# High halves of the first query and key weights by converting DMAs of GpSimd instead of ScalarE, no warm-up products in the preamble

## The diff under test

ScalarE's copies of `wq0` (four of 128x1024) and `wkt0` (two) are gone. Instead GpSimd, once the last piece of the transposed context is there, issues DMAs that read the f32 weights from memory again and write them as f16 into the same high-part buffers. The f32 copies are still loaded by SyncE for the low parts; these now wait for both transfers. The two 128-row blocks of a query half share one semaphore. The two batches of `warm_up` in the preamble are gone.

```diff
             for k in range(KK):
-                sp.dma_start(wq_sb[:, k, 0:QW], wq0[:, k, 0:QW]).then_inc(ld_wq[0][0][k], 16)
+                sp.dma_start(wq_sb[:, k, 0:QW], wq0[:, k, 0:QW]).then_inc(ld_wq[0][0], 16)
...
             def wq_low(l, k, i):
 
-                pool.wait_ge(wq_hi, 4 * l + 2 * i + k + 1)
+                if l == 0:
+                    pool.wait_ge(ld_wq[0][i], 16 * KK)
+                    pool.wait_ge(cast_wq[i], 16)
+                else:
+                    pool.wait_ge(wq_hi, 2 * i + k + 1)
                 low_parts(wq16[k][i][1], wq_part[k][i], wq16[k][i][0]).then_inc(wq_lo_g, 1)
...
             ln_pow(0)
+            pool.wait_ge(ld_ctxT[2], 16)
+            wq_highs = wq_hi_flat.rearrange("p (k n) -> p k n", k=KK)
+            def wkT0_cast(i):
+
+                pool.dma_start(wkT0_16[i][0].rearrange("p (h c) -> p h c", h=H // 2),
+                               wkt0[:, i * H // 2:(i + 1) * H // 2, :]).then_inc(cast_wkT0, 16)
+
+            for i in range(2):
+                pool.dma_start(wq_highs[:, :, i * QW:(i + 1) * QW], wq0[:, :, i * QW:(i + 1) * QW]).then_inc(cast_wq[i], 16)
+                if i == 0:
+                    wkT0_cast(0)
+
             def wkT0_lower(i):
 
-                pool.wait_ge(wkT0_high, i + 1)
+                pool.wait_ge(ld_wkT0[i], 16)
+                pool.wait_ge(cast_wkT0, 16 * (i + 1))
                 low_parts(wkT0_16[i][1], wkT0_part[i], wkT0_16[i][0]).then_inc(wkT0_low, 1)
 
             wq_low(0, 0, 0)
             wkT0_lower(0)
+            wkT0_cast(1)
             for k in range(KK):
                 wq_low(0, k, 1)
...
             pe.wait_ge(consts, 4)
-            warm_up(7, PV_BANKS[0])
 
             stream_T(0, 1)
-            warm_up(7, PV_BANKS[0])
             for i in range(KT):
                 keys(i)
...
             for i in range(KT):
                 square(i)
-                if i in (1, 3):
-                    wq_high(0, (i - 1) // 2, 0)
                 if i == 5:
                     wk_high(1)
-                if i == 6:
-                    wkT0_highs(0)
-                if i == 8:
-                    wq_high(0, 0, 1)
             query_squares(0)
             scaled_high(0)
             square(KT)
-            wq_high(0, 1, 1)
             query_r0(0)
             square(KT + 1)
             key_r0(0)
             for i in range(KT + 2, KT + 4):
                 square(i)
-            wkT0_highs(1)
             folded_high(0)
...
                 if j == 0:
-                    dve.wait_ge(wq_hi, 2)
+                    dve.wait_ge(ld_wq[0][0], 16 * KK)
+                    dve.wait_ge(cast_wq[0], 16)
                     dve.tensor_tensor(wq16[1][0][1], wq_part[1][0], wq16[1][0][0], ALU.subtract).then_inc(wq_lo_v, 1)
```

More of the change, by code:

```diff
@@ L233, in build @@
         ld_ctxT = [sem(f"ld_ctxT{i}") for i in range(3)]
-        ld_wq = [[[sem(f"ld_wq{l}_{i}_{k}") for k in range(KK)] for i in range(2)] for l in range(2)]
+        ld_wq = [[sem(f"ld_wq0_{i}") for i in range(2)], [[sem(f"ld_wq1_{i}_{k}") for k in range(KK)] for i in range(2)]]
         ld_wkT0 = [sem(f"ld_wkT0_{i}") for i in range(2)]
@@ L245, in build @@
         x_ps = sem("x_ps")
-        wkT0_high, wkT0_low = sem("wkT0_high"), sem("wkT0_low")
+        cast_wq, cast_wkT0 = [sem(f"cast_wq{i}") for i in range(2)], sem("cast_wkT0")
+        wkT0_low = sem("wkT0_low")
         wk_hi, wk_lo, ctxT_hi, ctxT_lo = sem("wk_hi"), sem("wk_lo"), sem("ctxT_hi"), sem("ctxT_lo")
@@ L365, in _ @@
             for k in range(KK):
-                sp.dma_start(wq_sb[:, k, QW:], wq0[:, k, QW:]).then_inc(ld_wq[0][1][k], 16)
+                sp.dma_start(wq_sb[:, k, QW:], wq0[:, k, QW:]).then_inc(ld_wq[0][1], 16)
             sp.dma_start(wkT0_part[1].rearrange("p (h c) -> p h c", h=h), wkt0[:, h:, :]).then_inc(ld_wkT0[1], 16)
@@ L1186, in scaled_high @@
                                scale=g3[:, 2:3]).then_inc(qT_hi, 1)
-            def wkT0_highs(i):
-                act.wait_ge(ld_wkT0[i], 16)
-                act.activation(wkT0_16[i][0], wkT0_part[i], ACT.Copy).then_inc(wkT0_high, 1)
             def query_r0(i):
```

## What the kernel has to compute

```python
x = x + _L0_xattn_ref(_layernorm(x), ctx_1024, Wq, Wk, Wv, Wo, gq, gk)
# _L0_xattn_ref
q = rmsnorm((hidden_states @ Wq).reshape(B, Sq, H, D), gq)
k = rmsnorm((encoder_hidden_states @ Wk).reshape(B, Skv, H, D), gk)
scores = jnp.einsum('bqhd,bkhd->bhqk', q, k) * scale
attn = softmax(scores); out = einsum(attn, v); return out @ Wo
x = x + ffn(layernorm(x)); x = x + L1_xattn(layernorm(x), ...); x = x + L1_ffn(layernorm(x))
```

## The kernel as it stood

| | |
|---|---|
| time, median of 3 | 216.49 us (212.06 to 216.59) |
| the profiled execution's own time | 211.11 us |
| its span, slowest core (core 1) | 209.4 us (all cores: 205.5 to 209.4) |
| busy: PE, VectorE, ScalarE, GpSimd | 84%, 71%, 67%, 56% |
| DMA | 22.13 MB, mean 106 GB/s |
| chain that ended last, by engine | PE 28%, DVE 27%, ACT 14%, POOL 12%, issue 8%, DMA 6% |

### Its profile

One profiled execution on the slowest core, in us unless ns is written; L12 is line 12 of the kernel. 1 busy time (PEld: TensorE's weight loads), 2 busy tenths in 40 slices (PEclk: granted clock), 3 DMA queues, 4 the chain that ended last, 5 costly groups with the idle time before them and its releaser, 6 DMA issues.

```text
span 209.4 us, 4668 instructions; the slowest of 8 cores (205.5 to 209.4 us)
## 1 busy us (share of the span) xinstructions
PE 176.6 (84%) x1869; PEld 143.7 (69%) x1869; DVE 148.6 (71%) x290; ACT 141.2 (67%) x264; POOL 118.0 (56%) x108
## 2 busy tenths in 40 slices
PE   6788699977789968889977895987699998989894
PEld 6554376754466868789766444877588897878793
DVE  2548797899969799797985885335775667673463
ACT  2697999775357597798752784175798989672161
POOL 2045689746468299487999310897008759347100
PEclk9999699999999999999999997896999999999999
DMA  4999898995000770000000000799400000000000
GB/s 97 327 296 264 242 287 263 331 321 203 5 0 2 219 282 3 3 0 0 3 2 2 3 0 0 244 302 312 180 0 3 0 3 0 0 6 0 0 6 14
DMA packets 6062, 22.13 MB, mean 106 GB/s; under 512 B 768, under 2 KB 2968, under 8 KB 5016
## 3 DMA queue, kind: packets, MB, share of 16 engines
q1 hardware_dynamic: 6040, 21.83, 33.8%
HBM read 21.77 MB, written 0.06 MB: 104 GB/s over the span
## 4 chain that ended last, share of the span: by engine, by line
PE 28%; DVE 27%; ACT 14%; POOL 12%; issue 8%; DMA 6%; SPq 3%; POOLq 0%; DVEq 0%; ACTq 0%
DMA wq_sb<-wq 6%; PE banks L625 5%; PE banks L550 5%; POOL wq_sb L415 5%; PE banks L594 5%; ACT S L1019 4%; DVE S L1368 4%; DVE S L1405 4%; DVE banks L1387 3%; PE banks L525 3%; ACT S L1065 3%; DVE macc L1387 3%; DVE ssq L1339 2%; PE banks L530 2%; POOL ff_region L415 2%
## 5 line engine op out<-in xcount | busy, mean ns | idle before, releaser
L625 PE MATMUL banks<-ctxN,S 125*112 125x129 f32 x384 | 52.1, 278 | 5.4 <-ACT S L1019 5.1
L625 PEld LDWEIGHTS banks<-ctxN,S 125*112 125x112 f32 x384 | 45.3, 176 | 9.2 <-ACT S L1019 7.0
L594 PE MATMUL banks<-qk,ctxT 128*125 128x224 f16 x288 | 36.0, 266 | 8.2 <-DVE S L1368 6.0
L550 PE MATMUL banks<-key_region,ctxT 128*125 128x512 f16 x144 | 35.7, 386 | 2.7 <-DVE ctxT L1594 1.4
L594 PEld LDWEIGHTS banks<-qk,ctxT 128*125 128x125 f16 x288 | 29.9, 139 | 9.7 <-DVE S L1368 8.6
L415 POOL TENSOR_TENSOR key_region<-key_region,gu_hi_sb 128x440 f16<-128x440 f32 (+1 forms) x20 | 21.2, 1065 | 19.5 <-ACT gu_hi_sb L989 15.5
L1019 ACT ACTIVATE S<-S 125x672 f32<-125x672 f32 x32 | 24.0, 764 | 8.4 <-DVE S L1405 7.9
L550 PEld LDWEIGHTS banks<-key_region,ctxT 128*125 128x125 f16 x144 | 18.8, 138 | 13.3 <-issue 2.6
L1405 DVE TENSOR_TENSOR S<-S,banks 125x672 f32<-125x672 f32 x26 | 21.8, 846 | 2.8 <-ACT msp L1014 1.6
L415 POOL TENSOR_TENSOR wq_sb<-wq_sb,wq_hi 128x512 f16<-128x512 f32 x14 | 17.8, 1280 | 10.5 <-ACT wq_hi L981 10.0
L1065 ACT ACTIVATE S<-banks,mbias 125x224 f32<-125x224 f32 x48 | 19.1, 452 | 3.9 <-PE banks L594 3.6
(11 more groups left out here) (202 smaller groups left out, 358.3 us busy)
## 6 DMA issues: line engine op xcount, KB each, us to landing
wq_sb<-wq SPq DMA_DIRECT2D x8, 512.0 KB, 16.0
key_region<-gu SPq DMA_DIRECT2D x2, 1760.0 KB, 17.1
vo_region<-wo SPq DMA_DIRECT2D x1, 2048.0 KB, 16.6
key_region<-wo SPq DMA_DIRECT2D x1, 2048.0 KB, 12.4
ff_region<-wd SPq DMA_DIRECT2D x1, 1664.0 KB, 8.3
key_region<-wk SPq DMA_DIRECT2D x4, 256.0 KB, 11.5
key_region<-wkt SPq DMA_DIRECT2D x2, 512.0 KB, 12.5
vo_region<-wv SPq DMA_DIRECT2D x1, 1024.0 KB, 18.3
```

The costliest lines, as they stand in the source:

```text
L550: mm = pe.matmul(b[0:KP, :], ctxT16[:, lc, t * KP:(t + 1) * KP], wk16[:, lw, g * HG * HD:(g + 1) * HG * HD], start=(n == 0), stop=(n == 2))
L594: mm = pe.matmul(b[0:KP, j * QG:(j + 1) * QG], ctxT16[:, lc, t * KP:(t + 1) * KP], qk16[:, lq, c], start=(n == 0), stop=(n == 2))
L625: mm = pe.matmul(averages[:, j, :], S[:, u % 2, t, j * 2 * T:(j + 1) * 2 * T], ctxN[:, t, :], start=(t == 0), stop=(t == KT - 1))
```

## A guess before measuring

Between 9 and 36 us full DMA engines, ScalarE's casts and TensorE's wait share the work; late second queries (+3.6 us) less 1 us taken back gave +2.6 us, 219.1 us, range 212.5 to 225.

## On the chip

Run time went up by 8.7%.

| | before | changed |
|---|---|---|
| time, median of 4 runs each | 214.28 us (211.26 to 216.59) | 229.16 us (228.4 to 230.0) |
| ratio, 95% interval | 1 | 1.0867 (1.078 to 1.0955) |
| profiled execution: its time, span of its slowest core | 211.11, 209.4 us | 228.4, 226.7 us |
| busy: PE, DVE, ACT, POOL (core 1; core 0) | 176.6, 148.6, 141.2, 118.0 us | 193.8, 147.1, 136.8, 121.0 us |
| DMA packets, MB | 6062, 22.13 | 6893, 23.69 |

A forecast was written before the change was run, and what follows sets the result against it.

The forecast's parts named there:

- late second queries: Second queries start near 33 us instead of 29.17, 3.6 us late, ahead of keys and first scores in TensorE's order.
- the second copy of 3 MB: Converting transfers read 3 MB of weights again through full DMA engines: an estimated 10 us more traffic at 300 GB/s.
- the warm-up products matter little: Without the 28 warm-up products the first keys may run at the lower clock, costing little since queries are late anyway.
- when the converted halves land: First queries' converted megabyte takes 7 us from about 10; both copies of the second query half land at about 28.
- the half rate of the prediction: Converting transfers share the full DMA engines with the plain loads, so a megabyte takes 7 us from about 10.
- the plain loads: Plain loads queue beside the converting transfers; the second query half, landed at 19.62 us before, comes at about 28.
- The gain that was taken back: ScalarE freed of six casts, some 6.4 us, and TensorE's 2.01 us wait for query squares: about 1 us taken back.
- the lower clock only for the first keys: Without warm-up products the first keys may run at the lower clock; costs little, no size given.

## Looking back

### Why the prediction had the direction right and the size far too small

The forecast was 219.1 us, 1.2% slower, in 212.5 to 225: 3.6 us for late second queries, less 1 us for the work taken from ScalarE. The measured time is 229.16 us, 8.7% slower (7.8 to 9.6%).

**The main cause.** The changed kernel is slower because its first score products start 12.1 us later (47.6 against 35.5 us, mean of the 8 cores): query and key products wait for converting transfers of GpSimd, which landed 12.3 to 15.8 us after their issue for the first query half, 18.5 to 25.5 us for the second and 9.1 to 17.0 us for the key halves, while plain loads kept the DMA engines full. From the first scores on nothing is lost at an unchanged clock. With TensorE's stops filled by products of ones the clock stayed at 0.975 or more, the rest of the span took 172.3 us as before (171.9), and the kernel was still 6.6% slower (5.7 to 7.5%). The rest of the 8.7% goes with a lower clock of TensorE. The same traffic into spare buffers, with nobody waiting, made the first scores only 2.3 us late, and its one execution with a clock of 0.97 or more on all cores took 211.05 us, as before the change. So some 9.8 of the 12.1 us, the difference of the two kernels, belong to the waits, and 2.3 us to the plain loads. When the transfers were issued some 5 us earlier, the first scores came 5.2 us earlier (42.4 us).

**What was right.** The engines were named as full, and the second copy of 3 MB as some 10 us of their time; the converting queue took 4.6% of 16 engines' span of 226.6 us, which is 10.4 us. That the second queries lie in TensorE's order ahead of the first scores, so that their delay passes on, was right: they were 9.8 us late in the mean of the cores (37.5 against 27.6), and the first scores 12.1. That the warm-up products matter little was right: without them alone the old kernel took 0.998 (0.990 to 1.006) of its time.

**The step that failed: when the converted halves land.** The prediction took bytes over half of the bandwidth: 1 MB in 7 us from about 10, in time for the first queries, for which it added nothing; the second half at about 28 and the second queries near 33, 3.6 us late. The first queries were in fact 7.2 us late (27.0 against 19.8) and the second 9.8, in the mean of the cores. In core 2's profile the first half landed 14.6 us after its issue, at 23.9, the second at 36.3, and the second queries started at 41.2 us. With only the key weights converted, a transfer that reads 0.5 MB and was alone in its queue was used on the slowest core 16.3 us after its issue (issued at 27.89, low part from 44.21). At 150 GB/s, the half rate of the prediction, it would have been 3.5 us. It moved 2 packets in the first 5 us and 137 in the next 10. On the eight cores such transfers landed after 8.6 to 16.4 us. The prediction had no term for a wait of that kind. The Trainium skill ("DMA: Bandwidth & Descriptors", section "Anatomy of one DMA — SWDGE (gpsimd) path") fits a transfer of GpSimd's with 2.0 us plus bytes over 436 GB/s; that would be an estimated 3.2 us for 0.5 MB. This case's engines were full, and the measured 16.3 us decides.

Once a converting transfer moved packets, it moved about as many as the plain loads: 277 beside 280 between 18 and 24 us on core 2 of the changed kernel (below), and 75 beside 84 between 33 and 39 us on the slowest core with only the key weights converted. There the plain packets wrote 15 KB each and the converting ones 2 KB, so equal numbers of packets are far from equal bytes. The Trainium skill ("DMA: Bandwidth & Descriptors", section "Queues, rings and completion order") has each engine take turns between its queues by packets. Both of these windows agree with it. The 2 packets beside 1064 between 27 and 33 us, with the transfer issued at 27.9, are no such turns; whether its queue had packets to offer by then is not shown.

The changed kernel's queues from 18 to 24 us (packets, MB written, share of the 16 engines):

```profile
q0 software_dynamic: 277, 0.52, 55.6%
q1 hardware_dynamic: 280, 1.00, 52.6%
```

**A term mis-sized: the plain loads.** The prediction had the plain load of the second query half come some 8 us later; with the traffic alone ScalarE could start on that load 3.1 us later on core 1 (22.76 against 19.62 us), and 1.5 us later in the mean of the cores. The error is on the other side of the sum, and too small to make up for the first.

**A term left out: the fourth transfer.** The second key half's transfer stands behind two low parts in GpSimd's order. With those late, it was issued at 29.9 us on core 0 and used at 44.9, and there it, not the second queries, held the first scores until 48.4 us. TensorE had such a stop on five of the eight cores, of 2.9 to 3.9 us. A late first transfer makes the last one late through the issuing engine's own order.

**The gain that was taken back did not exist.** The prediction took back 1 us for ScalarE's freed time and TensorE's wait. ScalarE was freed of six casts (busy 141.2 to 136.8 us), but it spent the time waiting: 9.4 us in one stop for the first queries on core 2. TensorE's old wait of 2.0 us for the squares went, and stops of 7.8 and 4.5 us took its place on core 2. VectorE, which writes one query low part, stood 11.0 us there for the same transfer with its key sums behind it.

**The clock.** The prediction had the lower clock only for the first keys. In each of the five executions of the changed kernel four to eight cores had a mean granted clock of 0.83 to 0.85; in the profiled one six were at 0.83 to 0.90. Core 0 (0.831) took 178.2 us from its first scores to its end, core 7 (0.984) 172.0 us, with nearly the same start of the scores (48.4 and 47.6 us): 6.2 us. In the mean of the cores it is 175.8 against 172.3 us with the stops filled, 3.5 us. It comes on top of the late start and is the smaller part. With the warm-up put back and the stops left, the kernel took 226.55 us in its profiled execution, where the clock was 0.94 to 0.96, and in three of its six executions two to four cores still had 0.84 to 0.85. With the stops filled, no core was below 0.968 in four executions. What brings the lower clock is open.

### What to carry to other kernels

Work moved from an engine to a DMA is free only if the transfer has landed before the engine's copy would have been made; in a stretch whose DMA share is 1.0, take the landing from the times from issue to landing in a profile of that stretch, not from bytes over bandwidth. Here it was 12.3 to 15.8 us for the first 1 MB, and 18.5 to 25.5 us for the one that stood third in its queue. Count for each new transfer where it is issued in its engine's program order, and what stands behind its first reader: here GpSimd, VectorE and TensorE all stood. Issuing earlier is not free either: 5 us earlier, a plain load of key weights came late instead, and TensorE stood 2.4 to 6.0 us for it. The delay by the added traffic alone (2.3 us here) says little about the price of waiting for it (some 9.8 us).

### What the hardware showed that was not expected

- A queue that has just been given a transfer can stay nearly silent beside a full one: with only the key weights converted, 2 packets between 27 and 33 us, the transfer issued at 27.9. In the changed kernel core 2's queue, given its first transfer at 9.34 us, moved its first 3 packets between 13.5 and 14 us. What makes it so was not tried, nor was the same transfer with the plain loads held back; that plain packets are small in this window (1064 packets for 1.74 MB, against 84 for 1.26 MB in the next) is seen, not shown to be the reason.
- TensorE's granted clock in the changed kernel was 0.81 of full speed in every window of 20 us from 80 to 140 us on core 0, between the two levels of 0.5 (1.2 GHz) and 1.0 (2.4 GHz). Core 6, whose queries also started late (25.0 us, core 0's 27.4) and had a stop ahead of them, had 1.0 from 40 to 120 us. Core 0's and core 6's windows from 100 us:

```profile
100.00:120.00 20.00, 18.97 (x188) 16.87 (x187) 16.99 (x33) 15.11 (x23) 16.85 (x14) 0.81 0.01 2
...
100.00:120.00 20.00, 17.79 (x206) 15.30 (x204) 16.99 (x34) 13.40 (x21) 17.52 (x14) 1.00 0.01 2
```

After the stop core 2 had 0.5 from 25 to 30 us; whether the stops also bring the long 0.81 stays open. For it speaks that all five executions of the changed kernel had cores at 0.83 to 0.85, and none of the four with the stops filled had. Against it speak the traffic into spare buffers, with no such stops, which had a mean of 0.85 to 0.86 on the four cores of one die in its profiled execution, and the kernel with the transfers issued 5 us earlier, which has stops of up to 6.0 us and 0.94 to 0.96 in its profiled execution (on another chip).
